# Gated cross-attention with ternary feed-forward: moved x normalisation, no barrier after the query stage, x1 transposes inside the last attention steps

### What does this kernel compute?

```python
# x (8,224,1024), ctx (8,750,1024), Wq/Wk/Wv 1024x1024, w1/w2 2816x1024, w3 1024x2816
q = layernorm(x) @ Wq.T;  kv = cat(ctx @ Wk.T, ctx @ Wv.T).reshape(b, m, 32, 32, 2)
k, v = kv[..., 0], kv[..., 1]                      # 32 heads of 32
attn = softmax(rmsnorm(q) @ rmsnorm(k).T * 32**-0.5)
x1 = x + tanh(g_xattn) * (attn @ v)
quant(w) = clip(round(w / (mean(|w|) + 1e-8)), -1, 1)
n = layernorm(x1)
out = x1 + tanh(g_ffn) * ((sigmoid(n @ quant(w1).T) * (n @ quant(w2).T)) @ quant(w3).T)
```

### What was edited?

Three places. In the query stage the statistics of tile i+2 move into the first column half of tile i, its normalisation into the second, and the weights' low halves move half a tile later. The wait of all engines after the query stage is gone: the first context tile is loaded and split before the last query half, and the last two query transposes and copies go into steps of the first attention unit. In the attention stage's end, 14 of the 16 tiles are loaded earlier and transposed one half (high or low) per step from step 8 of the tail on, through one PSUM bank; ScalarE copies out 7 of these 28 halves and VectorE 21; and the 32 matmuls of the first feed-forward block go in pairs into steps 20 to 35. The last two tiles are transposed inside the fifth feed-forward block, and the first eight blocks come in another order. Buffers are laid out anew so that these tiles have room of their own.

```diff
+        NX = 2 * (NL - 2)
+        ORDER = [(0, 0), (0, 1), (0, 2), (1, 0), (1, 1), (0, 3), (1, 2), (1, 3)]
+        ORDER += [(j, c) for j in range(2, FJ) for c in range(len(CH))]
+        def by_act(h):
+            return h % 2 == 0 and (h >= NX or h // 2 % 2 == 1)
+        def x_bank(h):
+            return 2 + max(h - NX, 0)
+        def xn_copied(eng, h):
+            wait(eng, xnTa_ready, act_halves(h))
+            wait(eng, xnTd_ready, h - act_halves(h))
+        def tail_step(k, r):
+            return (k - U) * NQ + r if k >= U else -1
+        Q_TAIL = ((0, 1, 2), (1, 6, 7))          # half, TensorE step, copy step
...
 # sync, query stage
+                if i == NT - 1:
+                    sp.wait_ge(xT_ready, NT)
+                    for n in range(3):
+                        load_ctx(n)
...
 # sync, k == U
                     sp.wait_ge(kv_ready, KT * U)
+                    for i in range(3):
+                        load_stage(i)
                     load_w(0, 0)
-                    load_w(0, 1)
+                    for i in range(3, NL - 2):
+                        load_stage(i)
...
 # vector, query stage
+                    if c == 0 and not last:
+                        x_norm(i + 2, par)
+                    if c == 1 and not last:
+                        x_norm2(i + 2, par)
+                    late = (i, 0) if c else (i - 1, 1)
+                    if late in W_A_SPLIT:
+                        ...
-                    if c == 1 and not last:
-                        x_norm(i + 2, par)
...
+                    if h == 2 * NT - 1:
+                        ctx_low(0)
                     half_norm(h, c)
-                if not last:
-                    x_norm2(i + 2, par)
...
-            phase_a_over(dve)                    # and on the other engines
...
 # scalar, at the end of each attention step (vector: not by_act(h))
+                    h = tail_step(k, r) - 9
+                    if 0 <= h < NX and by_act(h):
+                        x_out(h)
...
 # tensor
+            def x_half(h):
+                i = h // 2
+                if h % 2 == 0:
+                    pe.wait_ge(stage_in[i % 3], 16 * (i // 3 + 1))
+                if h == 0:
+                    pe.wait_ge(kpair_ready, KT * U)
+                elif h <= NX:
+                    xn_copied(pe, h)
+                for kc in range(KC):
+                    mm = pe.transpose(bank(x_bank(h), F16)[:, kc * P:kc * P + LT],
+                                      stage[:, i % 3, h % 2, kc * P:kc * P + P], identh[0:LT, 0:LT])
+                mm.then_inc(cnT_ready, 1)
...
 # tensor, after the scores and value products of a step
+                    q = tail_step(k, r)
+                    if 8 <= q < 8 + NX:
+                        x_half(q - 8)
+                    if 20 <= q < 36:
+                        for n in (2 * (q - 20), 2 * (q - 20) + 1):
+                            hidden_part(0, n)
...
-            for i in X_TRANSPOSED[0]:
-                xn_transpose(i)
...
-            hidden(0, 0, True)
...
+            for p in range(1, 4 * FJ):
+                for n in range(4 * KC):
+                    hidden_part(p, n)
+                    if p == 4 and n == 2 * KC - 1:
+                        pe.wait_ge(p_ready, U * NQ)
+                        for h in range(NX, NX + 4):
+                            x_half(h)
```

More of the change, by code:

```diff
@@ L186, in flamingo_kernel @@
         pc = ExitStack()
-        wraw = sb(pc, "wraw", [P, 2, 3, D], F32)
-        wneg = sb(pc, "wneg", [P, D], BF16)
-        w12q = sb(pc, "w12q", [P, 2, 2, KC, P], BF16)
         xnTh = sb(pc, "xnTh", [P, KC, TOK], F16)
         xnTl = sb(pc, "xnTl", [P, KC, TOK], F16)
-        w3q = sb(pc, "w3q", [P, FJ, D], BF16)
-        stage = sb(pc, "stage", [LT, 4, 2, D], F16)
+        stage = sb(pc, "stage", [LT, 3, 2, D], F16)
+        w12q = sb(pc, "w12q", [P, 2, 2, KC, P], BF16)
+        wraw = [sb(pc, "wraw0", [P, 3, D], F32)]
+        wneg = sb(pc, "wneg", [P, D], BF16)
         sg = sb(pc, "sg", [P, 2, 512], F32)
@@ L247, in flamingo_kernel @@
         x1_saved = [sem(f"x1_saved{i}") for i in range(3)]; cn_saved = sem("cn_saved")
-        stage_in = [sem(f"stage_in{i}") for i in range(4)]
+        stage_in = [sem(f"stage_in{i}") for i in range(3)]
         lmv_ready = sem("lmv_ready"); lve_ready = sem("lve_ready")
@@ L315, in splits, with halves_of, act_halves, cn_of @@
             return []
-        X_TRANSPOSED = ((0, 1, 2, 3, 4), (5, 6, 7), (8, 9, 10), (11, 12), (13,), (14, 15), (), ())
-        X_OUT = (range(0, 11), range(11, 13), range(13, 16), ())
+        NX = 2 * (NL - 2)
[3 more added lines that the diff above has]
+            return h % 2 == 0 and (h >= NX or h // 2 % 2 == 1)
+        def halves_of(c0, n):
+            return 2 * -(-(c0 + n) // LT)
+        def act_halves(h):
+            return sum(by_act(n) for n in range(h))
+        def x_bank(h):
[5 more added lines that the diff above has]
+            return (k - U) * NQ + r if k >= U else -1
+        def cn_of(i):
+            return cnb if i == NL - 1 else cn
         def stream_tiles(i, c):
@@ L337, in flamingo_kernel, with q_tail @@
                      (11, 0): (1, 0), (11, 1): (1, 2), (12, 0): (1, 4), (12, 1): (1, 6)}
-        W_B_SQUARES = {2: (0, 1), 4: (2, 3)}
-        W_B_SPLIT = {14 + n: n for n in range(KC)}
+        W_B_SQUARES = {8: (0, 1), 10: (2, 3)}
+        W_B_SPLIT = {18 + n: 2 * n for n in range(KC // 2)}
         def w_late(u):
             return u + 2 if u + 2 < G else None
-        def phase_a_over(eng):
-            eng.wait_ge(qTa_ready, 2 * NT)
-            eng.wait_ge(qTb_ready, 2 * NT)
+        Q_TAIL = ((0, 1, 2), (1, 6, 7))
+        def q_tail(k, r, step):
+            if k:
+                return []
+            return [c for c, pe_step, out_step in Q_TAIL if r == (pe_step if step == "stack" else out_step)]
         def phase_b_over(eng):
@@ L384, in load_stream, with load_ctx @@
                 sp.dma_start(cstream[:, n % 4, :, :], ctx_d[n, :, :, :]).then_inc(stream_in[n % 4], 16)
+            def load_ctx(n):
+                wait(sp, clo_ready, n - 2)
+                sp.dma_start(craw[:, n % 3, :, :], ctx_d[n, :, :, :]).then_inc(ctx_in[n % 3], 16)
             def step_a(i, par, last):
+                if i == NT - 1:
+                    sp.wait_ge(xT_ready, NT)
+                    for n in range(3):
+                        load_ctx(n)
                 if not last:
@@ L396, in step_a @@
                     load_w_kv(i // 6)
-            def load_ctx(n):
-                wait(sp, clo_ready, n - 2)
-                sp.dma_start(craw[:, n % 3, :, :], ctx_d[n, :, :, :]).then_inc(ctx_in[n % 3], 16)
             tiles_of_x(sp, step_a)
[L405 to L409, removed]
+            load_ctx(3)
+            save_q(2 * NT - 2, NT - 1, 0)
+            load_ctx(4)
+            load_ctx(5)
+            save_q(2 * NT - 1, NT - 1, 1)
             for c in range(2):
@@ L438, in cn_save, with load_stage @@
                 sp.wait_ge(cnl_ready, i + 1)
-                sp.dma_start(cn_d[toks, :, :], cn[rows, :, :]).then_inc(cn_saved, 16)
+                sp.dma_start(cn_d[toks, :, :], cn_of(i)[rows, :, :]).then_inc(cn_saved, 16)
+            def load_stage(i):
+                sp.wait_ge(cn_saved, 16 * (i + 1))
+                wait(sp, cnT_ready, 2 * (i - 2))
+                sp.dma_start(stage[:, i % 3, :, :], cn_d[i * LT:i * LT + LT, :, :]).then_inc(stage_in[i % 3], 16)
             def stack_k(v, part):
@@ L517, in _ @@
             unit_b(U, 0, U, None, None)
-            for i in (NL - 2, NL - 1):
-                x1_save(i)
             phase_b_over(sp)
[L524 to L534, removed]
@@ L535, in _ @@
-            cn_save(NL - 1)
-            for i in range(12, NL):
-                load_stage(i)
+            load_w(0, 1)
+            x1_save(NL - 2)
+            x1_save(NL - 1)
             def load_hid(m, par):
                 sp.dma_start(hid[par][:, :, :, :], hid_d[:, :, :, bass.ds(m * MP, MP)]).then_inc(hid_in[par], 16)
[L542 to L560, removed]
+            def save_hid(p):
+                j, c = ORDER[p]
+                c0, n = CH[c]
+                sp.wait_ge(hl_ready, p + 1)
+                sp.dma_start(hid_d[:, j, :, c0:c0 + n], hh[:, p % 2, :, 0:n]).then_inc(hid_saved[p % 2], 16)
@@ new lines, in _ @@
+            save_hid(0)
+            sp.wait_ge(wquant_ready, 3)
+            load_w(1, 0)
+            save_hid(1)
+            cn_save(NL - 2)
+            load_stage(NL - 2)
+            save_hid(2)
+            cn_save(NL - 1)
+            load_stage(NL - 1)
+            sp.wait_ge(wquant_ready, 6)
+            load_w(1, 1)
+            for p in range(3, 8):
+                save_hid(p)
+            for j in range(4, FJ):
+                sp.wait_ge(wquant_ready, 3 * (j - 1))
+                load_w(j // 2, j % 2)
+                for c in range(4):
+                    save_hid(4 * (j - 2) + c)
@@ L561, in _ @@
```

(205 more changed lines are left out.)

66 lines of the change are left out of this document (31 added, 35 removed).

### What does the profiler show before the change?

How to read it: one execution, slowest core, us unless ns; L and a number is a source line. 1 busy time by engine, 2 the same in 40 slices (tenths; PEclk the granted TensorE clock), 3 DMA queues, 4 the chain that set the end, 5 groups by cost and what they waited for, 6 DMA issues and landing times.

```text
span 2492.2 us, 48768 instructions
## 1 busy us (share of the span) xinstructions
PE 2390.7 (96%) x18361; PEld 1417.2 (57%) x18386; DVE 1435.4 (58%) x2522; ACT 1356.8 (54%) x2893; POOL 852.7 (34%) x857
## 2 busy tenths in 40 slices
PE   7997999999999999999999999858999999999999
PEld 5775466666666666666666666534555555544444
DVE  5664777777776777777777767634444444410000
ACT  4765688787787787877877877732111111110000
POOL 3563345555554645555646455410000000000000
PEclk9998999999999999999999999869999999999999
DMA  6684434343434343434444333334232333243451
GB/s 225 216 260 159 141 95 130 82 131 100 121 92 116 104 118 99 112 110 100 110 110 111 94 97 96 109 112 136 95 116 90 112 95 110 87 139 108 134 161 51
DMA packets 248971, 298.10 MB, mean 120 GB/s; under 512 B 110496, under 2 KB 205216, under 8 KB 248224
## 3 DMA queue, kind: packets, MB, share of 16 engines
q1 hardware_dynamic: 248736, 294.98, 40.8%
HBM read 196.22 MB, written 49.55 MB: 99 GB/s over the span
## 4 chain that ended last, share of the span: by engine, by line
PE 33%; POOL 31%; issue 31%; DMA 2%; DVE 1%; ACT 1%; POOLq 1%; SPq 0%; DVEq 0%; ACTq 0%
PE ps L1489 21%; POOL krs L664 13%; PE ps L1516 11%; POOL oinv L682 4%; POOL kms L659 3%; POOL qrs L625 3%; POOL osum L680 2%; POOL ca L694 2%; POOL osum L687 2%; POOL cn L708 1%; POOL oinv L684 1%; DMA stage<-x_normalised 1%; POOL qms L622 1%; POOLq L60 1%; ACT pf L897 0%
## 5 line engine op out<-in xcount | busy, mean ns | idle before, releaser
L1390 PE MATMUL ps<-wk,cpair 128*128 128x512 f16 x4608 | 1116.8, 379 | 8.2 <-DVE cpair L1104 6.9
L1217 DVE TENSOR_TENSOR plo<-pf,phi 125x448 f16<-125x448 f32 x768 | 504.7, 658 | 218.6 <-ACT phi L888 212.2
L1390 PEld LDWEIGHTS ps<-wk,cpair 128*128 128x128 f16 x4608 | 399.0, 97 | 382.4 <-issue 10.6
L897 ACT ACTIVATE pf<-ps 125x448 f32<-125x448 f32 x768 | 417.6, 544 | 244.7 <-PE ps L1408 232.0
L1489 PE MATMUL ps<-xnTh,w12q 128*128 128x512 f16 (+1 forms) x1408 | 480.1, 355 | 3.8 <-ACT xnTh L913 3.8
L1489 PE MATMUL ps<-xnTl,w12q 128*128 128x512 f16 (+1 forms) x1408 | 479.8, 354 | 0.0
L888 ACT ACTIVATE phi<-pf 125x448 f16<-125x448 f32 x768 | 444.3, 579 | 8.6
L664 POOL TENSOR_TENSOR krs<-kms,mhalf 125x8 f32<-125x8 f32 x192 | 328.6, 1712 | 15.1
L1408 PEld LDWEIGHTS ps<-qT,kst 128*125 128x125 f16 x1536 | 210.2, 139 | 149.8 <-DMA kst<-kpair 5.5
L1432 PE MATMUL ps<-val,phi 125*128 125x65 f16 x3072 | 281.9, 193 | 12.7 <-DVE plo L1217 12.2
L659 POOL TENSOR_TENSOR kms<-kss,keps 125x8 f32<-125x8 f32 x192 | 72.2, 376 | 623.5 <-DVE kss L1172 623.5
(11 more groups left out here) (112 smaller groups left out, 2667.0 us busy)
## 6 DMA issues: line engine op xcount, KB each, us to landing
gbuf<-in_wffn SPq DMA_DIRECT2D x66, 512.0 KB, 4.9
wraw<-in_wffn SPq DMA_DIRECT2D x66, 512.0 KB, 5.9
kst<-kpair SPq DMA_DIRECT2D x128, 250.0 KB, 4.6
cstream<-in_ctx SPq DMA_DIRECT2D x48, 500.0 KB, 4.4
craw<-in_ctx SPq DMA_DIRECT2D x48, 500.0 KB, 6.1
hid<-hidden SPq DMA_DIRECT2D x7, 2816.0 KB, 12.8
hidden<-hh SPq DMA_DIRECT2D x66, 256.0 KB, 2.1
kst<-kpair SPq DMA_DIRECT2D x128, 125.0 KB, 2.5
```

The source lines that it names most:

```text
L897: act.activation(pf[0:KW, e % 6, :], bank(3 + e % 3)[0:KW, 0:2 * S], ACT.Exp, bias=LN128, scale=SCALE).then_inc(p_ready, 1)
L1217: dve.tensor_tensor(plo[0:KW, e % 6, :, :], pf[0:KW, e % 6, :].rearrange("p (t n) -> p t n", t=2), phi[0:KW, e % 6, :, :], ALU.subtract).t ...
L1390: mm = pe.matmul(bank(pt)[:, :], cpair[:, n % RING, a, kc, :], wkp[g][:, w, kc, :], start=(kc == 0 and m == 0), stop=(kc == KC - 1 and m = ...
```

### How long did it take before?

| | |
|---|---|
| time, median of 3 | 2493.79 us (2493.74 to 2496.1) |
| profiled execution, own time | 2493.99 us |
| its span | 2492.2 us |
| TensorE busy | 2390.7 us, 96% |
| VectorE / ScalarE / GpSimd busy | 1435.4 / 1356.8 / 852.7 us |
| mean granted clock | 0.978 |

### What was predicted before the run?

TensorE was taken to bound the kernel, so gains could come only where it idles or runs at the lower clock. The terms 7 + 14 + 28 = 49 us took 2494 to 2445 us, 8 times in 10 between 2425 and 2466.

### Faster or slower?

New time over old: 0.9859, so faster.

The changed kernel takes 2460.43 us (median of 4, 2455.9 to 2461.12) against 2494.19 us for the kernel before (median of 4): ratio 0.9859, 95% interval 0.9846 to 0.9872, or 34 us less. The profiled execution took 2459.92 us with a span of 2458.1 us; TensorE is busy for 2380.9 us (97%), and its mean granted clock is 0.985.

A forecast was written before the change was run, and what follows sets the result against it.

The forecast's parts named there:

- The query stage: Query stage: 12.6 us of TensorE's waits for normalised x within reach; reordering VectorE's work was counted as 7 us gained.
- The seam: Query stage to attention: TensorE idle 14.6 us at clock 0.80; early first context tile gains 14 us, copies' cost deducted.
- The tail: From 1588 to 1700 us: filling 46.3 us of TensorE idle time, less 18 us for longer steps, gains 28 us.
- The strongest way to a slower kernel: Tail: 28 one-bank steps at 3.8 us add 62 us, last two tiles' loads 10; kernel near 2499 us.

### Why was the forecast half right?

The forecast was 2445 us, between 2425 and 2466: 7 us from the query stage, 14 from the seam between query stage and attention, 28 from the tail, where the last attention steps run without projections. The kernel came down from 2494.2 to 2460.4 us, 34 us. The direction was right, and each of the three places won time as forecast; two gains were smaller and one larger. That the total fell into the range owes something to luck: the 4.5 us that the query stage gave beyond its term made up for part of what the seam and the tail fell short.

**The main causes of the gain** are the filled tail and the earlier normalisation. From the last projection to the last feed-forward matmul the kernel before took 633.1 us and the changed one 610.4, that is 22.7 us less; this is read from the marks, and no run put the old tail back. From 1588 to 1700 us in the kernel before TensorE was idle for 46.3 us at a mean granted clock of 0.66, from 1576 to 1690 us in the changed one for 32.8 us at 0.81. With the old order of the query stage alone put back (x's normalisation, the weights' low halves, GpSimd's scalings), the changed kernel took 2471.9 us, so the new order is worth 11.5 us in these runs.

**The query stage: counted 7 us, measured 11.5.** The term was "VectorE has the same work in another order, so I count 7 us". As waits this was near: with the old order TensorE waits 12.8 us for x and 0.5 us for the normalised query heads (qhat), with the new one 0 and 7.7 us, a difference of 5.6. What the term lacked is the clock behind a wait: with the old order put back the same stretch of work took 7.8 us at a granted clock of 0.80 after a wait of 2.80 us, and 6.4 us at 1.00 after one of 0.24 us. This is not sure to come: one of the four long waits of that trace, of 2.93 us, and three of the four in the kernel before were followed by full-speed work. From the first query transposes to the last query matmul the changed kernel took 169.6 us, the kernel before 177.8 and the one with the old order put back 180.8; so about 3 of the 11.5 us go with the clock of these executions, and the term missed by less than the 11.5 say. The Trainium skill's page "TensorE: Matmul & The Clock Gate" (section "HAM oscillation — how this bites in real kernels") says of another kernel that its waits for DMA data let the array fall to the half clock and that the next piece of work then starts slow. The trace with the old order put back agrees behind three of its four long waits, as with those 7.8 us, and not behind the fourth.

**The seam: counted 14 us, worth 3.8. This is the step that failed.** The gap itself closed as forecast: the first projection came 11.9 us nearer to the last query matmul. The forecast took off only "what the copies of the last query tiles cost the first unit". Most of the 9.4 us that the first unit lost had another cause. The loads of feed-forward weights for four sums on VectorE are issued behind the last query stores, 17.0 us after the first projection instead of 1.8, and VectorE stood 7.59 us at the first of these sums, with the key that TensorE waited for next in its queue. The first attention unit, from the first projection to the first score, took 62.1 us instead of 52.7. With these sums some steps later in the first unit, it took 55.8 us and the kernel 2452.6 us, 7.9 us less, of which 1.5 were there before the first projection. With the old seam put back (the barrier and the old order of loads) it took 55.3 us and the kernel 2464.2 us, 3.8 us more; the times of the two kernels do not overlap (2462.0 to 2464.6 and 2455.9 to 2461.1 us), and the last projection came 4.0 us later. So the old seam had given these loads their time, and without it VectorE waited for them in the middle of the first unit. Whether the barrier or the order of the loads did so was not parted. The Trainium skill's page "PSUM — Partial Sum Buffer" (section "Engine vs sequencer instructions") calls the queues of ScalarE, VectorE and GpSimd strict first-in first-out. The trace agrees: the key's operation started at 234.76 us, behind the late sum at 233.63.

**The tail: counted 28 us, measured 22.7.** The mechanism was foreseen, the round trip through one bank (transpose, copy, next transpose) included: the forecast put each of the 28 steps that transpose a half at 2.2 us where it had been 1.6, and so 18 us of the idle time as given back. The new step was near, 2.15 us. The old one was mis-sized: the 57 us from which 1.6 was taken (1588 to 1645 us of the kernel before) hold most of the 14.2 us that TensorE waits after the attention for the first stored tile. From the last projection to the last score, 33 steps in either kernel, it was 41.2 us (1587.3 to 1628.5), 1.25 us a step, and is 65.6 (1575.6 to 1641.2); that is 24.4 us given back instead of 18. The odd ones of the first 20 halves in a second bank took the waits for copies from 18.5 to 10.6 us, the tail from 610.4 to 598.1 us and the kernel to 2450.3 us. What else is left stands in the waits: 5.1 us for the first stored tile, 4.5 us for the last, and 2.8 us at one transpose, where VectorE first waits for feed-forward weights and quantises them before it makes the copy that TensorE needs.

**The strongest way to a slower kernel**, the round trip through one bank at 3.8 us a step, did not come: the step took 2.15 us.

The parts do not add up exactly: 11.5 for the normalisation, 3.8 for the seam and 22.7 for the tail make 38.0 us, and 34 were measured. Beside the 9.4 us in the first unit, the marks show 3.1 us lost from the first score to the last projection, where TensorE runs at a lower clock around 275 us (0.66 from 270 to 280 us, in the kernel before 1.00 from 260 to 300), behind its wait of 5.5 us for the stacked keys of the first unit. None of the four edits brought this back: that wait was 5.2 to 7.4 us in all of them where the kernel before had 1.6, and the stretch took 1299.8 us with the old seam put back, 1300.3 with the old order of the query stage and 1301.1 with the sums later, where the kernel before took 1297.8. Which of the other moved pieces of work causes this was not tried.

### What carries over to other kernels?

When a barrier goes, look at what the engines and queues did while it lasted: a load that was hidden behind it may become the next wait, and an engine that works in order passes that wait on to work that did not need the load. Follow a gain through several marks and not to the first one only; here 24.2 us at the first projection were 11.7 at the last. When transposes go into the gaps of another loop, a single bank makes its steps as long as the round trip of transpose and copy; a second bank for 10 of 28 halves was worth 10 us. When the old length of a step is taken from a stretch, take the waits that lie in the stretch out first. A wait of TensorE of 2 to 3 us can cost more than itself, since the work behind it may run at the lower clock; here it did behind some of these waits and not behind others.

### What did the runs show of the chip?

The granted clock at the start of the kernel is not a property of the code. From 20 to 40 us, where the changed kernel and the kernels with the sums later, with the second bank and with the old seam issue the same work, it was 1.00, 0.91, 0.83 and 0.91; in the kernel before it was 0.74. In the trace of the changed kernel, 4.1 of the 12.3 us of the query stage are already there at the first query transposes (38.1 us instead of 42.2), but with the old order put back they came at 38.4 us as well, so this part is the clock's and not the new order's. It did not decide the stage: the last query matmul started between 206.2 and 208.7 us in all four kernels with the new order, and at 219.2 and 220.0 us in the two with the old one. That these two agree so well is chance: the kernel before lost 3.8 us at the start (42.2 against 38.4 us), and the one with the old order put back 3.0 us later in the stage, at a granted clock of 0.97 against 0.99.
